# Fourth layer norm laid over the last head set of grouped-query attention, and the exponential biased on ScalarE

## The chip, the cores and the metric

The kernel runs on one core of a Trainium2 chip. The metric is the device time of one execution in microseconds; the median of three runs of the kernel before is 3812.43 us (3810.39 to 3812.64). The core's engines are TensorE (PE, with its weight loads as PEld), VectorE (DVE), ScalarE (ACT), GpSimd (POOL) and SyncE (SP), which here only issues DMAs. Each engine runs its own instructions in order; they are tied together by semaphores.

## The reference

Two decoder layers on `x` of shape 16 x 128 x 512. Only the parts that matter here are shown.

```python
x = x + L0_attn(layernorm(x)); x = x + L0_xattn(layernorm(x), ctx, ctx); x = x + L0_ffn(layernorm(x))
x = x + L1_attn(layernorm(x), w_qkv, w_o, ...)      # grouped-query attention, the stage "gqa"
x = x + L1_xattn(layernorm(x), ctx_512, ...)        # latent attention, the stage "latent"
x = x + L1_ffn(layernorm(x), ...)

# L1_attn: 16 heads in 4 groups of 4, head size 128
q, k = layernorm(q) * w + b, layernorm(k) * w + b   # then rope on both
attn = softmax(causal(q @ k.T / sqrt(128)))
out = (attn @ v) * sigmoid(gate);  return out @ w_o.T

# L1_xattn: 16 heads
q_big = rope((h @ Wq.T) @ w_kc_q);  kv_r = rope(kv_c)
scores = (q_big @ W_qr) @ (kv_r @ W_kr).T;  attn = softmax(scores)
return ((attn @ kv_r) @ w_kc_kv) @ Wo.T
```

## The kernel before

The program is a chain of stages, each a block in which every engine has its own list, with a barrier behind each. `X`, the residual, stays in SBUF as 16 tiles of 128 tokens x 512.

`stage_norm` is the layer norm of all 16 tiles: VectorE takes statistics (`L146`), the root is ScalarE's, VectorE writes the normalised tile `z` (`L1123`), TensorE transposes it in four pieces (`L1156`), ScalarE writes the bf16 high half `zh` (`L1146`) and VectorE the low half `zl` (`L1128`). High and low halves stand for one f32 number in three bf16 products (`split_matmul`, `L1062` to `L1064`).

`stage_gqa` works on 4 sets of 4 heads, and in each on 16 tiles, so on 64 turns. The order on an engine is written out by hand: `staggered` gets a list of (lag, part) and runs, in turn i, every part for tile i minus its lag, in the order of the list, mostly in a hardware loop. TensorE's list begins with the projection of queries (`q`), the output product of the tile four turns back (`wo`), the transposes of the exponentials (`L2030`), keys and values, gate, transposed queries and keys, the transposed output (`L2047`), the product with values, and the scores. VectorE's list is: rotate (`L1969`, `L1972`, five `L1978`), residual (`L1927`), sum of exponentials (`L1938`), statistics of heads (five `L1951` and small ones, then `L1964`, which takes off the mean), low half of the output (`L1922`), reciprocal (`L1942` doubles the sum, `L1944`), maximum (`L1931`) and its subtraction from the scores (`L1934`), and the gating (`L1916` adds 1 to the tanh of half the gate and multiplies, `L1918` multiplies by the reciprocal). ScalarE takes `exp` of what `L1934` wrote (`L1895`) and `tanh` of half the gate (`L1881`). POOL raises the variance to the power -1/2 (`L1858`), multiplies by the sines (two `L1853`) and, in the last 8 tiles of each of the first three sets, splits the next set's weights, a piece per turn, into a high half (`L1755`) and a low half (`L1757`). TensorE starts a set when all 8 pieces are there.

`stage_latent` first runs `stage_latent_prepare`: the context and its rope table are loaded, VectorE rotates the keys (`L2129` to `L2133`), TensorE transposes them (`L2140`), ScalarE copies them out. Then comes `stage_norm` for the fourth norm ("n4"), with the products of weights by head laid beside it: for each of 16 heads `L2196` (latent keys by output weights) and `L2200` (rope weights), high halves on ScalarE (`L2208`, `L2210`) and low halves on VectorE (`L2216`, `L2218`). Its loads are issued at its start (`L2172` to `L2189`). Then the main block runs over 64 units; its first instruction on ScalarE is `L2266`.

## Time and profile before

| | us |
|---|---|
| median of three runs | 3812.43 |
| the profiled execution | 3811.73 |
| its span, first to last instruction | 3810.0 |
| PE busy | 3185.8 |
| DVE busy | 2853.1 |
| POOL busy | 1754.6 |
| ACT busy | 1509.4 |

The grouped-query stage's main block lies from about 1669 to 2531 us of the span, the key preparation and the fourth norm behind it to 2615 us, and the latent main block after that. In the profile a busy TensorE is not one at its peak, and a share of busy time is an average over stages; so the stretches are read one by one.

### The profile page before, as it was taken

Reading aid. Unit: us, or ns where it says so; the run is one execution under the profiler, and the core shown is the slowest. Engines: PE = TensorE matmul, PEld = TensorE weight load, DVE = VectorE, ACT = ScalarE, POOL = GpSimd, SP = SyncE. Lnnn points to the kernel's source line nnn. Section 1 sums busy time; section 2 is a strip of 40 time slices with the busy share of each in tenths; the row PEclk is TensorE's granted clock in tenths of the full one; section 3 lists DMA queues with packets and bytes.
Section 4 is the critical chain, followed back from the end, with each engine's and each line's share of the span. In section 5 each row is a group of like instructions: output and inputs, shape, how many; then the busy total and the mean of one; then the engine's idle time right before and its main releaser. Section 6 shows DMA issues by size and latency. Waiting matters only on the chain. (4 is left out here: it accounts for less than half of the span.)

```text
span 3810.0 us, 61282 instructions
## 1 busy us (share of the span) xinstructions
PE 3185.8 (84%) x17217; PEld 2000.9 (53%) x17442; DVE 2853.1 (75%) x4644; ACT 1509.4 (40%) x2498; POOL 1754.6 (46%) x1168
## 2 busy tenths in 40 slices
PE   3479974799899437669898999958999999978999
PEld 1168842588566424336565665634555555544444
DVE  5779966799777564388889897866878788885555
ACT  3567736677344212023232332324444444432111
POOL 1289942899411035154434253213666666651221
PEclk9689987899899558879999999979999999998999
DMA  3100011000100244220100000021000000000001
GB/s 125 45 1 1 0 45 45 1 0 0 56 23 14 105 176 106 63 82 1 39 0 31 8 0 0 0 59 52 12 11 11 11 11 11 6 20 25 25 25 44
DMA packets 56743, 122.44 MB, mean 32 GB/s; under 512 B 9596, under 2 KB 19308, under 8 KB 53904
## 3 DMA queue, kind: packets, MB, share of 16 engines
q1 hardware_dynamic: 50448, 111.54, 8.5%
q0 software_dynamic: 3920, 8.44, 1.1%
q10 hardware_dynamic: 2288, 1.34, 0.1%
q8 instruction: 49, 0.80, 0.1%
q14 instruction: 38, 0.31, 0.0%
HBM read 100.67 MB, written 20.64 MB: 32 GB/s over the span
## 5 line engine op out<-in xcount | busy, mean ns | idle before, releaser
L709 DVE TENSOR_TENSOR_SCAN X<-wq_in,pair 128x1024 f32<-128x1024 f32 x256 | 562.4, 2264 | 51.0 <-ACT wq_in L674 24.6
L751 POOL TENSOR_TENSOR X<-X,cbc 128x1024 f32<-128x1024 f32 x256 | 540.0, 2140 | 24.0 <-DVE X L709 21.0
L803 PE MATMUL pair<-X,ident_f 128*128 128x256 f32 x2048 | 488.2, 382 | 14.4 <-POOL X L751 14.4
L803 PEld LDWEIGHTS pair<-X,ident_f 128*128 128x128 f32 x2048 | 372.3, 191 | 65.0 <-POOL X L751 19.9
L674 ACT ACTIVATE wq_in<-dt,A 128x508 f32 (+1 forms) x512 | 325.2, 707 | 133.2 <-DVE X L709 132.9
L1858 POOL TENSOR_TENSOR g_rstd<-g_var,minus_half 128x5 f32<-128x5 f32 x64 | 102.2, 1597 | 518.3 <-DVE g_var L1963 518.3
L2331 POOL TENSOR_TENSOR l_A<-l_A,l_B 128x512 f32<-128x512 f32 x192 | 241.6, 1272 | 153.2 <-DVE l_B L2357 153.2
L1062 PE MATMUL pair<-g_wh,g_zh 128*128 (+2 forms) x738 | 255.8, 347 | 26.9 <-POOL g_wl L1757 23.6
L2337 POOL TENSOR_TENSOR l_yl<-l_A,l_yh 128x512 bf16<-128x512 f32 x192 | 222.2, 1158 | 115.3 <-ACT l_yh L2304 114.7
L1063 PE MATMUL pair<-g_wl,g_zh 128*128 (+2 forms) x766 | 266.3, 348 | 1.6
L1064 PE MATMUL pair<-g_wh,g_zl 128*128 (+2 forms) x768 | 267.0, 348 | 0.1
L2366 DVE SCALAR_TENSOR_TENSOR X<-pair,l_rsum,X 128x512 f32 (+1 forms) x256 | 189.8, 744 | 78.8 <-PE pair L1064 78.8
L792 PE MATMUL pair<-b_diag,dtuT 128*128 128x256 bf16 x1024 | 157.0, 277 | 13.7 <-DVE X L709 11.4
L1156 PE MATMUL pair<-ident_f,n_z 128*128 128x128 f32 x256 | 64.6, 403 | 93.1 <-DVE n_z L1123 93.1
L1062 PE MATMUL pair<-ff_zh,ff_wh 128*128 (+1 forms) x351 | 134.4, 383 | 2.0 <-PEq L1079 1.8
L2494 POOL TENSOR_TENSOR ff_wh<-ff_wf,zero 128x1536 bf16<-128x1536 f32 x11 | 30.2, 2748 | 227.8 <-PE pair L1064 227.6
L1063 PE MATMUL pair<-ff_zl,ff_wh 128*128 (+1 forms) x351 | 134.2, 382 | 0.1
L1064 PE MATMUL pair<-ff_zh,ff_wl 128*128 (+1 forms) x351 | 133.9, 381 | 0.1
L2357 DVE TENSOR_TENSOR l_B<-pair,l_tab 128x512 f32<-128x512 f32 x192 | 130.4, 679 | 3.2 <-PE pair L1064 3.2
L2357 DVE TENSOR_TENSOR l_A<-pair,l_tab 128x512 f32<-128x512 f32 x192 | 130.3, 679 | 2.6 <-POOL l_yl L2337 1.6
L792 PEld LDWEIGHTS pair<-b_diag,dtuT 128*128 128x128 bf16 x1024 | 99.6, 99 | 58.0 <-DVE X L709 15.5
L2304 ACT ACTIVATE l_yh<-l_A 128x512 bf16<-128x512 f32 x192 | 119.5, 623 | 25.9 <-POOL l_A L2331 25.8
(411 smaller groups left out, 8162.2 us busy)
## 6 DMA issues: line engine op xcount, KB each, us to landing
g_wf<-in_w_qkv SPq DMA_DIRECT2D x4, 2560.0 KB, 9.0
ff_wf<-in_ff_w SPq DMA_DIRECT2D x11, 768.0 KB, 4.3
cbc<-c_rows SPq DMA_DIRECT2D x8, 1024.0 KB, 7.7
ex_wf<-in_ex_w SPq DMA_DIRECT2D x8, 1024.0 KB, 6.0
l_wf<-in_w_latent SPq DMA_DIRECT2D x16, 512.0 KB, 3.5
ex_kept<-kept_counts SPq DMA_DIRECT2D x7, 1024.0 KB, 7.9
expert_sums<-moe_zeros SPq DMA_DIRECT2D x1, 4864.0 KB, 14.7
w_in_f<-in_w_in SPq DMA_DIRECT2D x1, 4096.0 KB, 13.3
```

What stands on the lines that cost most here:

```text
L674: ins = act.activation(out[:, :, n, 1:], src[:, :, 1:], ACT.Exp, scale=col(at(c.A, i), nq * SN + n))
L709: dve.tensor_tensor_scan(hst[:, k % RING, :], a, PR[k % 2][:], 0.0, ALU.mult, ALU.add).then_inc(h_ready, 1)
L751: g.tensor_tensor(hst[:, k % RING, :], hst[:, k % RING, :], cbc[:, nq, b0 * SN * P:(b0 + 2) * SN * P], ALU.mult).then_inc(hc_ready, 1)
L792: ins = pe.matmul(out[:, :, hh * HP:(hh + 1) * HP], dtuT[:, s, (b0 + b) * 2 + hh, :], bdiag[:, b0 + b, hh, nq * SN:(nq + 1) * SN, :], star ...
L803: ins = pe.matmul(out, c.ident_f[:], src[:, :, n, :], start=False, stop=(nq == NST // SN - 1 and p == 1 and n == SN - 1))
L1062: pe.matmul(out, lh, rh, start=start, stop=False)
L1063: pe.matmul(out, lh, rl, start=False, stop=False)
L1064: return pe.matmul(out, ll, rh, start=False, stop=stop)
L2331: g.tensor_tensor(A[:, n, :], A[:, n, :], B[:, n, :], ALU.add).then_inc(y_ready, 1)
L2337: g.tensor_tensor(yl[:, s * NQC + n, :], A[:, n, :], yh[:, s * NQC + n, :], ALU.subtract).then_inc(yl_ready, 1)
L2357: ins = dve.tensor_tensor(rows(buf[:, chunk, :]), src, repeated(tab[:, which, chunk, :], 4), ALU.mult)
L2366: dve.scalar_tensor_tensor(xt, b_out[j % 2], at(rsum, i % 4)[:, j:j + 1], xt, ALU.mult, ALU.add).then_inc(x_done, 1)
```

## The change

It does four things. In the grouped-query stage the subtraction of the maximum goes: VectorE writes the maximum times -1/sqrt(128), and ScalarE takes the exponential from PSUM head by head with that as its bias. The sigmoid is made as 0.5 tanh + 0.5 in a second pass on ScalarE, so that the doubling of the sum goes and the gating is one operation per head. The fourth norm is taken out of the latent stage: while the last set runs, each finished tile gets its statistics, power, normalisation and two halves, and two transposing DMAs on SP write `zh` and `zl`, which are now one pair of buffers for several stages. The latent stage's loads for the products by head are issued during the grouped-query stage, the key rotation goes to POOL beside the products by head, and the key transposes stand behind the last four heads. Buffers of both stages are pieces of one array, `arena`. In `staggered` an unrolled turn now passes its own number to the conditions.

```diff
-                step(i, i % 2, a)
+                step(i, i % 2, i)
@@ stage_gqa, SP
+                e = latent_early(c)
+                sp.wait_ge(wl_ready, SETS * PIECES)
+                sp.dma_start(e["wqk"], d["w_qk"].rearrange("r (a h) n -> a r h n", a=2)).then_inc(first_l["wqk"], 16)
+                sp.dma_start(e["wk"], d["w_kckv"].rearrange("h k d -> k h d")).then_inc(first_l["wk"], 16)
+                sp.wait_ge(wo_ps, L)
+                sp.dma_start(e["kv"], d["ctx"].rearrange("b t d -> t b d")).then_inc(first_l["kv"], 16)
...
+                for t in range(NT):
+                    sp.wait_ge(nl_ready, t + 1)
+                    for j, ap in enumerate((zh, zl)):
+                        sp.dma_start_transpose(ap[:, :, t * P:(t + 1) * P], zp[:, t % 2 * 2 + j, :]).then_inc(turned[t % 2], 16)
...
@@ POOL
+                def norm_root(i, s):
+                    g.wait_ge(nv_ready, i - L + 1)
+                    g.tensor_tensor(c.rstd[:, s:s + 1], c.var[:, 1, s:s + 1], c.mhalf[:, 0:1], ALU.pow).then_inc(nr_ready, 1)
+                staggered(g, U, [(0, root), (0, sines), (5, norm_root, last_set(5))]
@@ ScalarE
-                    act.activation(at(th, i % 4), b_g, ACT.Tanh, scale=0.5).then_inc(th_ready, 1)
+                    act.activation(at(th, i % 4), b_g, ACT.Tanh, scale=0.5).then_inc(tanh_ready, 1)
...
+                    act.activation(at(th, i % 4), at(th, i % 4), ACT.Copy, scale=0.5, bias=0.5).then_inc(th_ready, 1)
-                    act.activation(ex[:, s, :], ex[:, s, :], ACT.Exp, scale=scale).then_inc(exp_ready, 1)
+                    for h in range(HS):
+                        hh = slice(h * P, (h + 1) * P)
+                        act.activation(ex[:, s, hh], b_s[:, hh], ACT.Exp, bias=nmx[:, s, h:h + 1], scale=scale).then_inc(exp_ready, 1)
+                def norm_high(i, s):
+                    t = i - L
+                    act.wait_ge(nz_ready, t + 1)
+                    wait(act, turned[s], t // 2 * 32)
+                    act.activation(zp[:, 2 * s, :], zr[:, s, :], ACT.Copy).then_inc(nh_ready, 1)
@@ VectorE
-                    dve.scalar_tensor_tensor(o[:], at(th, i % 4), 1.0, b_o, ALU.add, ALU.mult).then_inc(go, 1)
-                    dve.wait_ge(go, i + 1)
-                    dve.tensor_tensor(heads(o[:]), heads(o[:]), spread(at(rsum, i % 4), DH1), ALU.mult).then_inc(o_ready, 1)
+                    for h in range(HS):
+                        hh = slice(h * DH1, (h + 1) * DH1)
+                        dve.scalar_tensor_tensor(o[:, hh], b_o[:, hh], at(rsum, i % 4)[:, h:h + 1], at(th, i % 4)[:, hh],
+                                                 ALU.mult, ALU.mult).then_inc(go, 1)
-                    dve.tensor_tensor(heads(ex[:, s, :]), heads(b_s), spread(mx[:, s, :], P), ALU.subtract).then_inc(sub_ready, 1)
+                    dve.tensor_scalar(nmx[:, s, :], mx[:, s, :], -scale, None, ALU.mult).then_inc(nmx_ready, 1)
-                    dve.tensor_scalar(sm[:, s, :], sm[:, s, :], 2.0, None, ALU.mult).then_inc(sum2, 1)
+                def norm_stats(i, s):
+                    t = i - L
...
+                    dve.bn_stats(c.st[:, s, :], at(c.X, i % NT)).then_inc(ns, 1)
+                    dve.wait_ge(ns, t * 2 + 1)
+                    dve.tensor_copy(c.var[:, 2, s:s + 1], c.st[:, s, 0:1])
+                    dve.bn_aggr(mv, c.st[:, s, :]).then_inc(ns, 1)
+                    dve.wait_ge(ns, t * 2 + 2)
+                    dve.tensor_scalar(c.var[:, 1, s:s + 1], mv[:, 1:2], LN_EPS, None, ALU.add).then_inc(nv_ready, 1)
+                def norm(i, s):
...
+                    dve.tensor_scalar(zr[:, s, :], at(c.X, i % NT), c.var[:, 0, 2 * s:2 * s + 1], c.rstd[:, s:s + 1],
+                                      ALU.subtract, ALU.mult).then_inc(nz_ready, 1)
+                def norm_low(i, s):
+                    dve.wait_ge(nh_ready, i - L + 1)
+                    dve.tensor_tensor(zp[:, 2 * s + 1, :], zr[:, s, :], zp[:, 2 * s, :], ALU.subtract).then_inc(nl_ready, 1)
-                staggered(dve, U, [(1, rotate), (4, residual), (2, total), (0, stats), (3, o_low), (2, recip), (1, shift),
-                                   (2, normalise)], peel=4)
+                staggered(dve, U, [(1, rotate), (4, residual), (2, total), (0, stats), (3, o_low), (2, recip), (7, norm_low, last_set(7)),
+                                   (1, shift), (6, norm, last_set(6)), (5, norm_stats, last_set(5)), (2, normalise)],
+                          peel=4, cuts=NCUTS)
@@ stage_latent, the block ahead of the main one (stage_latent_prepare and the norm "n4" are gone)
+        def _(g):
+            step(g.tensor_tensor(t[:, :, 0:half], kv[:, :, half:], repeated(ktab[:, 1, 0:half], NT), ALU.mult))
+            step(g.tensor_tensor(t[:, :, half:], kv[:, :, 0:half], repeated(ktab[:, 1, half:], NT), ALU.mult))
+            step(g.tensor_tensor(kvr, kv, repeated(ktab[:, 0, :], NT), ALU.mult))
+            step.wait()
+            g.tensor_tensor(flat(kvr), flat(kvr), flat(t), ALU.add).then_inc(kv_ready, 1)
...
+            for h in range(NH2):
+                wait(pe, qkl_ready, h - 1)
...
+                pe.matmul(bank(c, 4 + h % 2), wk[:, h, :], wo[:, h % WO_RING, :], start=True, stop=True).then_inc(c_ps, 1)
+                if h >= NH2 - NB:
+                    if h == NH2 - NB:
+                        pe.wait_ge(kv_ready, 1)
+                    turn(h - NH2 + NB)
```

On VectorE, a turn in which no further statistics of heads follow reads so in the kernel before (`g_ol` is the low half of the output, `g_exp` the shifted scores).

```order
L1922 TENSOR_TENSOR g_ol<-pair,g_oh 128x512
L1942 TENSOR_SCALAR g_sum<-g_sum 128x4
L1944 RECIPROCAL g_rsum<-g_sum 128x4
L1931 TENSOR_REDUCE g_max<-pair 128x4
L1934 TENSOR_TENSOR g_exp<-pair,g_max 128x512
L1916 SCALAR_TENSOR_TENSOR g_o<-g_tanh,pair 128x512
L1918 TENSOR_TENSOR g_o<-g_o,g_rsum 128x512
```

The same turn of the last set in the changed kernel, where every buffer of the stage is called `arena`, and `L2073`, `L2068` and `L2057` to `L2062` are the norm's low half, normalisation and statistics.

```order
L1995 TENSOR_TENSOR arena<-pair,arena 128x512
L2015 RECIPROCAL arena<-arena 128x4
L2073 TENSOR_TENSOR arena<-arena 128x512
L2004 TENSOR_REDUCE arena<-pair 128x4
L2007 TENSOR_SCALAR arena<-arena 128x4
L2068 TENSOR_SCALAR arena<-X,ln_var,ln_rstd 128x512
L2057 BN_STATS ln_stats<-X 128x6
L2059 COPY ln_var<-ln_stats 128x1
L2060 BN_AGGR ln_var<-ln_stats 128x2
L2062 TENSOR_SCALAR ln_var<-ln_var 128x1
L1990 SCALAR_TENSOR_TENSOR arena<-pair,arena 128x128 x4
```

The low half of one tile stands ahead of the maximum, the normalisation and statistics of two others between the maximum and the gating, which is four operations now.

On SP, before, the loads for the products by head stand behind the grouped-query stage (`L1830` ends its block).

```order
L1749 DMA g_wf<-in_w_o 128x4x512
L1830 UNCONDITIONAL_BRANCH
L1095 UNCONDITIONAL_BRANCH
L2172 DMA l_wf<-in_w_latent 128x1024
L2184 DMA l_tab<-in_rope_q 128x768
L2185 DMA l_wk<-in_w_kckv 128x16x128
L2186 DMA l_wqk<-in_w_qk 64x8192
L2189 DMA l_wo<-in_w_lo 128x512 x16
```

After, they stand in its block, ahead of the 32 transposing DMAs, of which the first two are shown.

```order
L1779 DMA arena<-in_w_o 128x4x512
L1877 DMA arena<-in_w_qk 128x1x4096
L1878 DMA arena<-in_w_kckv 128x16x128
L1880 DMA arena<-in_ctx 128x16x128
L1881 DMA arena<-in_rope_kv 128x256
L1882 DMA arena<-in_w_lo 128x8x512
L1886 DMA_TRANSPOSE zh<-arena 128x4x128
L1886 DMA_TRANSPOSE zl<-arena 128x4x128
```

Half of the output weights, the first head's weights and the query table are still loaded in the latent stage.

## Rows read from the trace of the kernel before

**Rows 1.** The page: span; one group of section 5 (columns as in its heading).

```profile
span 3810.0 us, 61282 instructions
...
L751 POOL TENSOR_TENSOR X<-X,cbc 128x1024 f32<-128x1024 f32 x256 | 540.0, 2140 | 24.0 <-DVE X L709 21.0
```

**Rows 2.** Busy time by stretches: us, then busy us (count) of each engine.

```profile
2214.00:2297.00 83.00, 75.56 (x457) 47.49 (x464) 79.51 (x175) 23.52 (x54) 43.74 (x31) 1.00 0.00 0
...
2331.00:2506.00 175.00, 173.90 (x1072) 112.84 (x1092) 145.45 (x407) 56.20 (x126) 49.36 (x42) 1.00 0.00 0
...
2531.20:2615.00 83.80, 45.23 (x208) 28.73 (x208) 54.51 (x92) 30.86 (x55) 0.00 (x0) 0.74 0.44 113
```

**Rows 3.** The same stretches for line L1934 alone, which runs once per tile.

```profile
2114.00:2214.00 100.00, 5.53 (x8) 1.00 0.00 0
2214.00:2297.00 83.00, 4.15 (x6) 1.00 0.00 0
```

**Rows 4.** Timeline of VectorE in a slow tile: start us, us, instruction, [idle before].

```profile
2266.92 0.82 DVE L1964 TENSOR_TENSOR g_raw<-g_raw,g_var 128x640 f32<-128x640 f32 x1
...
2269.40 0.69 DVE L1934 TENSOR_TENSOR g_exp<-pair,g_max 128x512 f32<-128x512 f32 x1
...
2270.72 2.19 DVE L1918 TENSOR_TENSOR g_o<-g_o,g_rsum 128x512 f32<-128x512 f32 x1
2272.83 2.50 DVE L1969 TENSOR_TENSOR g_rc<-g_raw,g_wcos 128x640 f32<-128x640 f32 x1
2275.46 0.82 DVE L1972 TENSOR_TENSOR g_rc<-g_rc,g_rs 128x640 f32<-128x640 f32 x1
2276.42 1.40 DVE L1978 SCALAR_TENSOR_TENSOR g_rot<-g_rc,g_rstd,g_rbias 128x128 f32<-128x128 f32 x5
```

**Rows 5.** Timeline of POOL beside it.

```profile
2267.17 1.60 POOL L1858 TENSOR_TENSOR g_rstd<-g_var,minus_half 128x5 f32<-128x5 f32 x1 [6.31 <-DVE g_var L1963]
...
2270.68 1.68 POOL L1755 TENSOR_TENSOR g_wh<-g_wf,zero 128x896 f32 x1
2272.53 2.12 POOL L1757 TENSOR_TENSOR g_wl<-g_wf,g_wh  x1 [0.17 <-POOL g_wh L1755]
```

**Rows 6.** Lines of VectorE in a fast tile: count, busy us, mean ns, idle before.

```profile
L1969 DVE TENSOR_TENSOR g_rc<-g_raw,g_wcos 128x640 f32<-128x640 f32 x1 | 0.8, 819 | 0.0
...
L1918 DVE TENSOR_TENSOR g_o<-g_o,g_rsum 128x512 f32<-128x512 f32 x1 | 0.7, 692 | 0.0
```

**Rows 7.** Waits from 2200 to 2320 us: us in total, times, longest.

```profile
PE pair L1062 <- POOL g_wl L1757: 7.9, 1, 7.9
```

**Rows 8.** Timeline of VectorE and of ScalarE after the grouped-query stage.

```profile
2530.47 0.69 DVE L1927 TENSOR_TENSOR X<-X,pair 128x512 f32<-128x512 f32 x1 [4.54 <-PE pair L1064]
2539.51 2.29 DVE L2129 TENSOR_TENSOR l_kvr<-lp_kv,lp_tab 128x2048 f32<-128x2048 f32 x1 [8.35 <-DMA lp_tab<-in_rope_kv]
...
2551.39 9.59 DVE L146 BATCH_NORM_STATS2 ln_stats<-X  x16 [5.00 <-PEq L2110]
...
2532.54 0.02 ACT L2119 MOVE_SHAPE lp_kv<-in_ctx  x1 [7.33 <-PEq L137]
...
2615.08 1.33 ACT L2266 ACTIVATE l_wh<-l_wf 128x256 bf16<-128x256 f32 x4 [0.89 <-PEq L1079]
```

**Rows 9.** Timeline of VectorE in the norm ahead of the stage, beside POOL.

```profile
1634.32 1.41 DVE L163 SCALAR_TENSOR_TENSOR ln_var<-ln_var 128x16 f32<-128x16 f32 x1
```

**Rows 10.** Lines of VectorE from 2550 to 2615 us.

```profile
L1123 DVE TENSOR_SCALAR n_z<-X,ln_mean,ln_rstd 128x512 f32 (+1 forms) x16 | 8.6, 541 | 0.1
```

**Rows 11.** Timeline of TensorE in the head products, first and last.

```profile
2574.08 2.05 PE L2196 MATMUL pair<-l_wo,l_wk 128*128 128x512 f32 x2 [8.97 <-DMA l_wo<-in_w_lo]
...
2577.64 1.11 PE L1156 MATMUL pair<-ident_f,n_z 128*128 128x128 f32 x4
...
2582.15 1.02 PE L2196 MATMUL pair<-l_wo,l_wk 128*128 128x512 f32 x2
...
2609.86 1.02 PE L2196 MATMUL pair<-l_wo,l_wk 128*128 128x512 f32 x2
...
2611.67 1.12 PE L2196 MATMUL pair<-l_wo,l_wk 128*128 128x512 f32 x2
```

**Rows 12.** DMA issues to landing: from 2530 us, then one tile's (n_z, 256 KB).

```profile
l_wqk<-in_w_qk SPq DMA_DIRECT2D x1, 2048.0 KB, 20.6
...
l_wk<-in_w_kckv SPq DMA_DIRECT2D x1, 0.5 KB, 11.5
...
DMA to landing us min/median/max: 2.0/2.1/5.6
```

306 lines of the change are left out of this document (163 added, 143 removed).

## The prediction

> **What bounds the kernel now.** I read the page for the span, then busy time by stretches of the grouped-query stage, then single steps of VectorE and POOL in time order, the waits, and last the timeline from that stage's end to the start of the latent stage's main block, for these are the two places that the change touches. The span is 3810.0 us [rows 1], its execution took 3811.73 us, and the median of the runs is 3812.43 us: I sum against 3811.7 and neglect the 0.7 us.
>
> The grouped-query stage works through 4 sets of 16 tiles. It has two paces. In the fast one a tile costs 100/8 = 12.5 us [rows 3], as in nearly the whole last set; from 2331 to 2506 us TensorE is busy 173.90 of 175 us at full clock and VectorE 145.45 [rows 2]: TensorE is the bound. From 2214 to 2297 us a tile costs 83/6 = 13.8 us [rows 3] and VectorE is busy 79.51 of 83 us [rows 2]: there VectorE is the bound. This is where POOL splits the next set's weights, 8 pieces in each of the first three sets, and the single rows say what happens. `L1918` (two operands in SBUF) takes 2.19 us and `L1969` 2.50 us beside POOL's `L1755` and `L1757` [rows 4, 5]. Without POOL beside them the same two take 692 and 819 ns [rows 6]. `L1918` starts at 2270.72 and ends about 0.5 us after `L1755` (2272.36), `L1969` about 0.7 us after `L1757` (2274.65), so each sits until POOL's instruction has ended and then runs at its own length: a lock, not a slowdown. VectorE's operations with an operand in PSUM (`L1934`, 0.69 us while POOL works) are untouched. At the end of a set TensorE waits once 7.9 us for the last piece [rows 7]. After the stage comes an expensive bridge: the last residual ends at 2530.47 + 0.69 = 2531.2, and the latent main block starts at 2615.1 [rows 8]: 83.9 us, in which TensorE is busy 45 us at a mean clock of 0.74 [rows 2].
>
> **The change part by part.**
>
> Exponential and gating, all 64 tiles. VectorE loses `L1934` (0.6 us from start to next start) and the doubling in the reciprocal (0.16 us and a gap of some 0.2); it gains a 128x4 `tensor_scalar`, about 0.2. `L1916` and `L1918` (1.3 us together) become four 128x128 operations with one operand in PSUM; at the pitch of `L1978`, 1.40 us for five [rows 4], that is 1.1 us. So VectorE loses about 1.0 us, and, while POOL splits, also the 1.5 us in which `L1918` waited. ScalarE gains four short exponentials for one of 0.63 us and a second pass over tanh (0.6 us, from its other 128x512 copies); it is busy 56.20 of 175 us [rows 2], and I cost it at nothing: the four end before TensorE needs them, since its list has the projection of one tile and the output product of another, 24 of its longest products, first. If that cover went, 0.5 us per tile would show. In the 12.5 us tiles nothing of all this is worth anything: TensorE's work is the same.
>
> In the slow tiles I rebuild the cycle from the end of `L1964` (time 0, at 2267.74). POOL must do the power (to +1.0), two sines (to +3.0), then the two halves of the piece, 1.67 and 1.74 us net. VectorE reaches `L1969` at about +2.9 (0.6 low half, 0.3 reciprocal, 0.7 maximum, 0.2, 1.1), so it now comes ahead of or between these; `L1969` holds the lock 0.7, `L1972` 0.7 and the five `L1978` have both tensors in SBUF. Whichever order they fall into, POOL's 3.0 + 1.67 + 1.74 and VectorE's 0.7 + 0.7 + 1.4 add up behind one another to about +9.2; residual and sum (1.2) and statistics to the end of `L1964` (2.7) make 13.1 us. The same count for the kernel before gives 13.9 against the 13.83 of the rows. So 13.1 for 13.8: 0.7 us for 7 tiles of three sets = 15 us. Bounds: 0 (nothing, if the lock just moves to other operations) and 21 x 1.35 = 28 us (all at TensorE's pace). The one open point is whether `L1978` waits for POOL. No row has it beside POOL; the nearest has `L163`, of the same kind with two SBUF tensors, at 1.41 us beside a POOL operation, 128x16 only [rows 9], so I take it that it waits. The stop at the set's end keeps its 7.9 us, plus up to 0.9 from `L1969` and `L1972` getting ahead of the last piece: +1 us over three. Together -14.
>
> The Trainium skill (SBUF — State Buffer, the section on who interferes with whom) says that a VectorE instruction with two SBUF inputs shares a port pair with a GpSimd instruction that reads SBUF, that the pair is held for a whole instruction, and that one with at most one SBUF input is free. By that rule 13.1 us per tile stands and the four gating operations stay 0.3 us each beside POOL; without it for `L1978` the sum would be the 12.5 us of the first rival. The rows at `L1918` and `L1934` agree.
>
> Norm laid over set 3. Each tile adds to VectorE statistics (0.60 from 9.59/16 [rows 8]), a copy, an aggregate and a small operation (0.6 with their waits), the normalisation (541 ns [rows 10]) and the low half (0.69, as other 128x512 subtractions [rows 4]): 2.4 us. VectorE has 145.45/14 = 10.4 us of work per tile [rows 2]; minus 1.0 plus 2.4 is 11.8, and with the waits between dependent small ones and the lock, since the low half now falls on POOL's sines (up to 1.0 us) and the added power (1.0 us net) on `L1969`, 12.5 to 13.2. I take 12.8 in 11 tiles: +3 us; bounds 0 and +2 per tile (all lock waits in full), +22.
>
> The end of the stage. The last residual comes 0.5 us later, as the norm stands ahead of the last gating. Behind it one tile after the other goes through: low half 12, norm 13, statistics 14 (2.3 us), then power, norm and statistics (1.0 + 0.5 + 1.2), power and norm again (1.0 + 0.5), ScalarE's copy 0.5, low half 0.7, and some 0.6 of hand-overs: +8.3 us. Then the two transposing DMAs of the last tile, which the trace does not have. From below: a 256 KB tile written with whole rows landed in 2.1 us [rows 12]. From above: the weights `l_wk`, in small pieces, landed in 11.5 us [rows 12]. A tile here is 128 KB, nearer the first; I take 3 us each, one behind the other: 6 us (bounds 2 and 23). In the steady state the 6 us lie beside 12.5 us of a tile, and nothing but ScalarE's copy two tiles later waits for them.
>
> The Trainium skill (DMA: Bandwidth & Descriptors, the section on latency and other measured facts) gives a DMA transpose an effective 261 GB/s; by that the 128 KB would take 0.5 us plus a landing, and the tail an estimated 5 us instead of 6.
>
> The bridge. The whole of the key preparation (2532 to 2551 [rows 8]) and of the norm (16 statistics, 16 transposes) goes; the 16 heads of products stay, now with nothing between them. Per head TensorE needs 1.81 us warm (2609.86 to 2611.67) and 3.56 cold (2574.08 to 2577.64) [rows 11]. TensorE will be cold after a tail of over 15 us; before, the third head's product at 2582.15 was the first at full speed, 1.02 us for 2.05 [rows 11]: 2 heads cold 7.1 + 14 warm 25.3 = 32.5; 16 transposes 1.7; ScalarE's last copies 2.3: 36.5 us. The rotation of the keys moves to POOL: 1024 elements take 2.14 us there [rows 1], so 2.1 + 2.1 + 4.3 + 4.3 = 13 us, hidden by 12 heads (25 us); its VectorE neighbours read PSUM. Barriers and starts as before, 1.4 and 0.9 (2531.2 to 2532.5, and ScalarE's idle time ahead of 2615.1 [rows 8]), plus 0.3: 39 us. The loads (`l_wqk`, 20.6 us before [rows 12]) are taken in during set 3 and hidden by 200 us of it; uncovered they would cost the 9 us in which TensorE waited before [rows 11]. Sum: 0.5 + 8.3 + 6 + 39 = 54 instead of 84: -30 us.
>
> Everything: -14 + 3 - 30 = -41. 3811.7 - 41 = 3771 us.
>
> **The rivals.**
> 1. Slow tiles fall to TensorE's 12.5 us: `L1978` does not wait, 28 us instead of 15. For it: VectorE is rid of 2.5 us. Against: [rows 9]. 3757 us.
> 2. VectorE becomes the bound under the norm: 14.0 us in 11 tiles, +17 instead of +3, for each lock wait delays the maximum and with it the next tile's statistics. For it: only 0.7 us is left of 12.5. Against: TensorE's 9 us between scores and the next rotated queries are slack. 3785 us.
> 3. Slower: the transposing DMAs. The last set starts near 2303 us, so its first low half is ready about 2303 + 7.5 x 12.5 = 2396 us; 16 pairs one behind the other end at 2396 + 16D, and the latent block follows. The main case ends the stage at 2546, so each later microsecond is one on 3771: from an end at 2588, D = 12 us per pair (6 per DMA), the change no longer pays. For it: two-byte elements scattered over partitions, and 11.5 us for small pieces in [rows 12]; against: only 128 KB. At 7 us per DMA, D = 14, the end is 2620: 3844 us.
> 4. The split tiles gain nothing, the lock only moves: 3785 us.
>
> **How the numbers follow.** Main case 0.47, rival 1 0.12, rival 2 0.16, rival 3 0.13, rival 4 0.12 (it shares its time with 2). What a measurement tells from no change is about 0.2%, 7.6 us. Slower: 0.11 of rival 3, whose mild cases (D near 12) make up most of 0.03 for no change; faster 0.86. The range reaches from rival 1 with a short tail (3753) over rivals 2 and 4 with a longer one (3798); the main case's own is 3760 to 3781.
>
> **What would show it.** In the changed profile: fast tiles still 12.5 us, slow ones 13.1, with `L2040` or `L2043` and one of `L2049` carrying the lock waits; the stop before sets 1 to 3 still near 8 us; 12.8 us per tile in the second half of set 3; transposing DMAs landing in 3 us; some 15 us from the last residual to the end of the stage, and 37 us of head products with two cold heads. The forecast is wrong if a transposing DMA takes 6 us or more, if VectorE is full in set 3, or if the head products wait for a load.

## The result, and the profile after

The changed kernel takes 3796.34 us (median of six runs, 3794.23 to 3797.09) against 3811.73 us of the kernel before in the same comparison: a ratio of 0.9957, with a 95% interval of 0.9946 to 0.9967. So it is 15.4 us faster. Forecast were 41 us, 3771 us; the sign was right and the time lies in the range, but the gain is a little over a third of the forecast one.

The two traces are cut at the same events: the first maximum of the grouped-query stage, the first of the last set, the last one, the end of the last residual, the first product by head, and ScalarE's first weight copy of the latent main block.

| stretch, us | before | after | difference | forecast |
|---|---|---|---|---|
| first maximum to that of the last set | 643.6 | 630.2 | -13.4 | -14 |
| to the last maximum | 184.2 | 189.4 | +5.2 | +3 |
| to the end of the last residual | 16.4 | 17.6 | +1.2 | +0.5 |
| to the first product by head | 42.9 | 13.9 | -29.0 | -26.9 |
| to the latent main block | 41.0 | 61.4 | +20.3 | -3.6 |
| all of it | 928.1 | 912.5 | -15.6 | -41 |

(The forecast's bridge of 53.4 us after the last residual is split here at the first product: 8.3 + 6 + 1.7 = 16 ahead of it, 37.4 from it on.) The rest of the program is within 0.5 us of what it was: the latent main block 2 us longer, what follows it nearly 3 us shorter. One row of the table carries the miss.

From the page of the changed kernel, the span:

```profile
span 3794.0 us, 62184 instructions
```

Busy time of the changed kernel by stretches: slow tiles of the third set, all of the last set, the tail behind the last residual, and the block of products by head up to where the clock rises (us; then busy us and count of PE, PEld, DVE, ACT, POOL; granted clock, DMA share, GB/s).

```profile
2231.00:2284.00 53.00, 50.72 (x312) 31.68 (x310) 51.38 (x124) 20.20 (x52) 30.55 (x22) 1.00 0.00 0
...
2317.40:2507.00 189.60, 186.69 (x1149) 118.57 (x1148) 165.51 (x502) 79.32 (x202) 58.12 (x54) 0.99 0.13 35
2524.56:2538.45 13.89, 0.00 (x0) 0.01 (x1) 6.05 (x16) 1.89 (x3) 1.46 (x2) 0.59 0.38 76
2538.45:2595.20 56.75, 56.73 (x134) 30.91 (x135) 18.67 (x30) 16.32 (x30) 13.62 (x4) 0.50 0.16 54
```

The last row is the result. From the first product by head to 2595.2 us TensorE is busy in 56.73 of 56.75 us, and all the time it is granted 0.50, that is 1.2 of its 2.4 GHz. In the kernel before, too, the block began at half clock, but there the third head was at full speed [rows 11]. Here are the same lines of the changed kernel, TensorE's timeline at the start, in the middle and at the end of the block:

```profile
2538.47 1.62 PE L2289 MATMUL pair<-arena 64*128 64x128 f32 x6 [14.63 <-PEq L167]
2540.02 2.07 PE L2294 MATMUL pair<-arena 128*128 128x512 f32 x2
2542.02 1.65 PE L2289 MATMUL pair<-arena 64*128 64x128 f32 x6
...
2567.08 1.65 PE L2289 MATMUL pair<-arena 64*128 64x128 f32 x6
2568.66 2.07 PE L2294 MATMUL pair<-arena 128*128 128x512 f32 x2
...
2593.71 1.06 PE L2281 MATMUL pair<-ident_f,arena 128*128 128x128 f32 x4
2594.70 1.19 PE L2289 MATMUL pair<-arena 64*128 64x128 f32 x6
2595.82 1.12 PE L2294 MATMUL pair<-arena 128*128 128x512 f32 x2
```

A head costs 3.58 us (2567.08 to 2570.66) and nothing stands between the products. Only in the last head, after three groups of key transposes (`L2281`), does the large product run in 1.12 us instead of 2.07.

A slow tile of the changed kernel, VectorE and then POOL beside it:

```profile
2256.99 0.17 DVE L2015 RECIPROCAL arena<-arena 128x4 f32 x1
...
2257.77 0.74 DVE L2007 TENSOR_SCALAR arena<-arena 128x4 f32<-128x4 f32 x1
2258.43 1.12 DVE L1990 SCALAR_TENSOR_TENSOR arena<-pair,arena 128x128 f32<-128x128 f32 x4
2259.46 2.30 DVE L2040 TENSOR_TENSOR arena<-arena 128x640 f32<-128x640 f32 x1
2261.89 2.30 DVE L2043 TENSOR_TENSOR arena<-arena 128x640 f32<-128x640 f32 x1
```

```profile
2255.91 1.60 POOL L1913 TENSOR_TENSOR arena<-arena,minus_half 128x5 f32<-128x5 f32 x1 [5.37 <-DVE arena L2034]
2257.49 1.96 POOL L1908 TENSOR_TENSOR arena<-arena 128x320 f32<-128x320 f32 x2
2259.41 1.67 POOL L1785 TENSOR_TENSOR arena<-arena,zero 128x896 f32 x1
2261.27 2.23 POOL L1787 TENSOR_TENSOR arena<-arena  x1 [0.19 <-POOL arena L1785]
```

Where before `L1918` and `L1969` sat out POOL's two halves of a piece [rows 4, 5], now `L2040` and `L2043` do, 2.3 us each instead of 0.82, and the four gating operations (`L1990`) take 1.12 us beside POOL. That is the forecast picture. New is `L2007`: a 128x4 operation that takes 0.17 us with POOL idle (at 2507.69 in the trace) and 0.74 here, beside POOL's sines; the reciprocal of the same size takes 0.17 beside POOL's power, and 0.17 beside its sines too (at 2391.90).

### The profile page after: what moved, and what is told of

Same layout as the page of the kernel before. It is cut to its first block and busy times, and to the rows that moved or that the text cites. A ratio compares the mean times of both kernels' runs of the same rounds, so it can differ in the third digit from the quotient of the medians.

```text
span 3794.0 us, 62184 instructions
## 1 busy us (share of the span) xinstructions
PE 3216.1 (85%) x17378; PEld 2004.7 (53%) x17378; DVE 2807.8 (74%) x4744; ACT 1577.3 (42%) x2750; POOL 1781.7 (47%) x1188
## 5 line engine op out<-in xcount | busy, mean ns | idle before, releaser
L1092 PE MATMUL pair<-arena 128*128 128x512 bf16 (+1 forms) x960 | 364.8, 380 | 6.6 <-DVE arena L1995 2.3
L1093 PE MATMUL pair<-arena 128*128 128x512 bf16 (+1 forms) x960 | 364.6, 380 | 0.0
L1094 PE MATMUL pair<-arena 128*128 128x512 bf16 (+1 forms) x960 | 364.5, 380 | 0.0
L1913 POOL TENSOR_TENSOR arena<-arena,minus_half 128x5 f32<-128x5 f32 x64 | 103.2, 1613 | 482.8 <-DVE arena L2034 482.8
L2415 POOL TENSOR_TENSOR arena<-arena 128x512 f32<-128x512 f32 x192 | 241.6, 1272 | 152.8 <-DVE arena L2441 152.8
L1092 PE MATMUL pair<-arena,zh 128*128 (+2 forms) x768 | 268.1, 349 | 25.7 <-POOL arena L1787 23.4
L2421 POOL TENSOR_TENSOR arena<-arena 128x512 bf16<-128x512 f32 x192 | 222.2, 1158 | 116.9 <-ACT arena L2388 116.7
L1093 PE MATMUL pair<-arena,zh 128*128 (+2 forms) x768 | 268.4, 349 | 0.0
L1094 PE MATMUL pair<-arena,zl 128*128 (+2 forms) x768 | 268.1, 349 | 0.0
L2441 DVE TENSOR_TENSOR arena<-pair,arena 128x512 f32<-128x512 f32 x384 | 250.7, 682 | 6.3 <-PE pair L1094 4.6
L2450 DVE SCALAR_TENSOR_TENSOR X<-pair,arena,X 128x512 f32 (+1 forms) x256 | 190.5, 746 | 79.8 <-PE pair L1094 78.4
L1094 PEld LDWEIGHTS pair<-arena 128*128 128x128 bf16 (+1 forms) x960 | 94.1, 98 | 113.8 <-issue 1.0
L1092 PEld LDWEIGHTS pair<-arena 128*128 128x128 bf16 (+1 forms) x960 | 94.4, 98 | 109.7 <-issue 4.7
L1093 PEld LDWEIGHTS pair<-arena 128*128 128x128 bf16 (+1 forms) x960 | 94.1, 98 | 98.7 <-issue 1.6
L1092 PE MATMUL pair<-zh,ff_wh 128*128 (+1 forms) x352 | 134.1, 381 | 1.8 <-PEq L1109 1.8
## 6 DMA issues: line engine op xcount, KB each, us to landing
w_in_f<-in_w_in SPq DMA_DIRECT2D x1, 4096.0 KB, 13.5
```

Source lines behind the costliest of these rows:

```text
L1092: pe.matmul(out, lh, rh, start=start, stop=False)
L1093: pe.matmul(out, lh, rl, start=False, stop=False)
L1094: return pe.matmul(out, ll, rh, start=False, stop=stop)
L2415: g.tensor_tensor(A[:, n, :], A[:, n, :], B[:, n, :], ALU.add).then_inc(y_ready, 1)
L2421: g.tensor_tensor(yl[:, s * NQC + n, :], A[:, n, :], yh[:, s * NQC + n, :], ALU.subtract).then_inc(yl_ready, 1)
L2441: ins = dve.tensor_tensor(rows(buf[:, chunk, :]), src, repeated(tab[:, which, chunk, :], 4), ALU.mult)
```

## The experiments

All were compared with the kernel before on the same chip; their own medians are set against the changed kernel's 3796.3 us, and the stretches of their traces against the table above. In these comparisons the kernel before came out between 3810.4 and 3816.6 us, so a few microseconds between the medians of two of them say nothing by themselves; the stretches do. "Dead work" writes to banks that nobody reads.

### The first term alone

The kernel before with the part of the diff that concerns `exp`, `tanh`, `shift`, `recip` and the gating; no norm in the last set, no early loads.

> The kernel before (3811.7 us) with only the exponential biased on ScalarE, the sigmoid's second pass and the gating in one operation per head; the norm, the key preparation and the loads stay where they were. Theory of the first term: all of what the first three sets gained comes from here. The fourth set begins 13.5 us earlier, as in the changed kernel (2330.6 against 2317.5 less 0.4), slow tiles 13.05 us, the last set at 12.5: 3798 us. Rival (the lock only moves, and the gain of the sets is due to the new placing of buffers): 3812 us.

Measured: 3795.6 us (3794.4 to 3797.6), ratio 0.9950 (0.9933 to 0.9967). The first three sets take 630.1 us, the last maximum comes 184.1 us later, the bridge is as before. The first theory holds: all 13.5 us of the sets come from here. The median is lower than the 3798 by 2 us, about what these medians scatter. And this part alone is as fast as the whole change: what the rest of it, the norm in the last set and the shorter bridge, gained as it stands is 2 us by the stretches and nothing by the medians.

### Transposes beside the products

```diff
+            def company(g):
+                for j in range(4):
+                    pe.transpose(bank(c, g)[:, j * P:(j + 1) * P], c.ident_f[:], c.ident_f[:])
             for h in range(NH2):
+                if h < NH2 - NB:
+                    company(h % 4)
```

> The changed kernel (3796.3 us), with four transposes of the identity laid ahead of each of the first 12 heads of the head products, as the kernel before had four of the norm's there. They are dead work. In the changed kernel TensorE is busy without a gap from 2538.45 to 2595.2 us and is granted only half clock, 3.58 us per head. Theory A (the products alone leave the clock down, and what the norm's transposes did beside them was to lift it): the clock rises some 7 to 10 us after the first head, as before; 2.5 heads at 4.43 us, 13.5 at 2.3 and 3 us at the end make 45 us for the block instead of 61.4: about 3780 us. Theory B (the clock comes back only some 60 us after it fell, whatever stands in the block): all of it stays at half clock and the 12 groups cost 0.86 us each: 3806 us.

Measured: 3775.9 us (3773.8 to 3776.8), ratio 0.9898 (0.9882 to 0.9915). The block takes 41.9 us instead of 61.4. The stretches of this kernel:

```profile
2537.90:2543.30 5.40, 5.36 (x16) 3.45 (x16) 0.58 (x2) 1.09 (x2) 5.37 (x3) 0.50 0.01 2
2543.30:2575.00 31.70, 31.70 (x161) 20.57 (x161) 16.92 (x27) 14.57 (x27) 8.25 (x2) 1.00 0.31 96
```

More work, 20 us less time. Theory B is out, A stands: full clock 5.5 us after the first transposes (2543.49).

### The key transposes earlier, with no work added

```diff
-                if h >= NH2 - NB:
-                    if h == NH2 - NB:
+                if 4 <= h < 4 + NB:
+                    if h == 4:
                         pe.wait_ge(kv_ready, 1)
-                    turn(h - NH2 + NB)
+                    turn(h - 4)
```

> The changed kernel with the key transposes beside heads 4 to 7 instead of 12 to 15, no work added; the last 8 heads have products alone. Theory A1 (transposes lift the clock, and once up it holds under the products alone): rise some 10 us after head 4 begins, then 1.81 us per head: 14.3 + 8.9 + 4.6 + 14.5 + 3 = 45 us instead of 61.4, about 3780 us. Theory A2 (they lift it, and it falls again when they stop): 5 to 8 us gained, about 3790 us. Theory B (a fixed time after the fall): 3796 us, rise at about 2595 us as before the edit.

Measured: 3779.2 us (3777.4 to 3781.5), ratio 0.9909 (0.9893 to 0.9926); block 44.3 us. The clock rose at 2556.8, 1.5 us after the first group of transposes began (2555.29), and stayed full through the eight heads behind them:

```profile
2552.00:2556.60 4.60, 4.60 (x13) 2.90 (x14) 1.69 (x3) 1.64 (x3) 0.00 (x0) 0.50 0.24 61
...
2561.00:2575.00 14.00, 14.00 (x63) 7.80 (x61) 8.55 (x14) 7.49 (x14) 0.00 (x0) 1.00 0.12 39
```

A1: the products alone do not lift the clock, but in these eight heads they do not let it fall either.

### TensorE kept busy through the tail

```diff
+                pe.wait_ge(rq, U)
+                for j in range(116):
+                    pe.transpose(b_q[:, j % 4 * P:(j % 4 + 1) * P], c.ident_f[:], c.ident_f[:])
```

> The changed kernel with 116 transposes of the identity behind TensorE's last output product, so that it is busy through the tail of the grouped-query stage (from 2524 to about 2537 us, where it idled); nothing is added beside the heads. Dead work. Theory A1 (the clock holds under the products once it is up): the block begins at full clock and takes 16 x 1.81 + 4 x 0.45 + 3 = 34 us instead of 61.4, about 3769 us. Theory A2 (the products alone let it fall): it begins at full clock, falls within the block, and the gain is under 10 us, about 3788 us. If the tail stays at half clock in spite of the transposes: 3796 us.

Measured: 3794.2 us (3791.7 to 3798.7). The tail ran at full clock (0.99 from 2526.5 to 2542.6), but TensorE stopped for 3.0 us ahead of the first head, and 1 us into the block the clock was half, to 2598.4. That looked like A2, against the run before it; the stop was the other candidate, so it was shortened:

> The changed kernel with 130 transposes of the identity in the tail instead of 116 and nothing beside the heads (dead work). With 116 of them TensorE stopped for 3.0 us ahead of the first head, and the clock, full until then, was half from 1 us into the block on; but in the run with the key transposes beside heads 4 to 7 it stayed full through heads 8 to 15, which had none. Theory A1 (the products alone don't lift the clock but hold it; what lost it was the stop): the stop is now about 1.5 us, and if that is short enough the block takes 34 us instead of 61.4: about 3769 us. Theory A2 (the products alone let it fall): 3795 us, with the clock half from the first microseconds of the block.

Measured: 3794.6 us (3792.8 to 3796.6). The stop was 1.47 us, and it went the same way:

```profile
2526.00:2538.30 12.30, 12.30 (x114) 12.15 (x112) 4.96 (x13) 1.89 (x3) 1.45 (x2) 1.00 0.59 87
2539.86:2540.90 1.04, 1.04 (x7) 0.92 (x8) 0.00 (x0) 0.10 (x1) 1.04 (x1) 1.00 0.00 0
2540.90:2595.50 54.60, 54.60 (x128) 29.05 (x128) 18.57 (x30) 16.20 (x30) 12.57 (x4) 0.50 0.18 56
```

So a tail at full clock is worth nothing if the heads come next. That leaves two readings: the stop brings the clock down, whatever follows, or the first heads do behind a stop. For them 64 transposes in one run were laid ahead of the first head, once without the fill and once with it:

```diff
+            for j in range(64):
+                pe.transpose(bank(c, j // 4 % 4)[:, j % 4 * P:(j % 4 + 1) * P], c.ident_f[:], c.ident_f[:])
             for h in range(NH2):
```

> The changed kernel (3796.3 us) with 64 transposes of the identity in one run ahead of the first head, nothing beside the heads, no fill of the tail (dead work). They follow one another without a stop into the first head. Theory A1 (products with 64 rows do not lift the clock but hold it, if nothing stops ahead of them): it rises within the transposes, which then take some 10 us, and holds: 10 + 16 x 1.92 + 1.8 + 3 = 45.5 us for the block instead of 61.4, 3781 us. Theory A2 (at the head of the block they let it fall): 10 + about 60, 3805 us.

Measured: 3779.2 us (3778.8 to 3784.7), ratio 0.9912 (0.9896 to 0.9929). The clock rises at 2542.6 within the transposes and stays up through all 16 heads:

```profile
2536.99 9.92 PE L2285 MATMUL pair<-ident_f 128*128 128x128 f32 x64 [14.63 <-PEq L167]
2546.84 0.93 PE L2292 MATMUL pair<-arena 64*128 64x128 f32 x6
2547.70 1.13 PE L2297 MATMUL pair<-arena 128*128 128x512 f32 x2
2548.76 0.93 PE L2292 MATMUL pair<-arena 64*128 64x128 f32 x6
```

> The same with the 130 transposes in the tail as well, which keep the clock full to a stop of 1.5 us. Theory S (the stop brings the clock down some 1 to 2 us later, whatever follows): half clock 1 us into the 64 transposes, which lift it again, and then as without the fill. Theory H (it was the first heads that brought it down): full clock through the transposes, 7 us for them, and a fall, if any, only behind them. By A1 and H: 7 + 35.5, 3778 us; by A2: 3803 us.

Measured: 3779.3 us (3777.5 to 3781.1). The granted clock is full from the tail over the stop (1.53 us, ahead of 2541.77) and through the heads; the 0.99 of the first row is its left edge, where the clock had just risen:

```profile
2525.30:2541.77 16.47, 14.94 (x134) 14.41 (x132) 6.73 (x16) 1.89 (x3) 1.48 (x3) 0.99 0.35 65
2541.77:2548.88 7.11, 7.11 (x65) 6.94 (x65) 0.00 (x0) 0.00 (x0) 7.11 (x3) 1.00 0.00 1
2548.88:2583.00 34.12, 32.49 (x145) 18.60 (x144) 19.98 (x32) 18.82 (x36) 6.54 (x2) 1.00 0.30 89
```

A1 and H: the stop of 1.5 us does not end the full clock here. Put right behind such a stop (1.47 us), the heads with their 64-row products lost it after 1.1 us and did not get it back by themselves; behind 7 us of transposes the same heads keep it. That is one traced execution of each kernel, and it holds for a stop of this length only: one of 2.4 us follows below. As a cure it is not the best: the transposes cost 7 to 10 us of what they give.

### How much company, and of what kind

Two transposes in place of four (`range(2)`):

> The changed kernel with two transposes of the identity ahead of each of the first 12 heads, where the run with four of them rose to full clock 5.4 us after the first head, held it, and took 3775.9 us. Theory A (some company beside the products lifts and holds the clock, and two are enough): 12 x 0.22 us less than with four: 3773 us. Theory A' (two are too few): most of the block at half clock, 12 x 0.43 us on top of the changed kernel: 3801 us, or something between.

Measured: 3796.3 us as median of seven runs, of which six lie between 3795.0 and 3797.9 and one at 3780.1; the profiled one has half clock to 2592.4. A' is the nearer: two are on the edge, in six runs of seven too few. The run at 3780.1 left no trace; that its clock rose early is a guess from its time.

In each of the first 12 heads the product of line `L2294` once more instead of transposes:

```diff
+                if h < NH2 - NB:
+                    pe.matmul(bank(c, h % 4), wk[:, h, :], wo[:, h % WO_RING, :], start=True, stop=True)
```

> The changed kernel; in each of the first 12 heads the 128x512 product in f32 is done a second time into an idle bank, in place of any transposes (dead work). TensorE is as busy as before. Theory A-any (any more work on TensorE beside the heads lifts the clock): 2.5 heads at 5.6 us, then 2.8 us each: 53 us for the block instead of 61.4, about 3788 us. Theory A-kind (what lifts it is the kind of work, transposes, and not how much there is): half clock throughout, 12 x 2.0 us on top: 3820 us.

Measured: 3781.5 us (3781.4 to 3783.2), ratio 0.9921 (0.9905 to 0.9938); full clock 5.6 us after the first head began, block 47.9 us. Transposes have nothing special: more work in which all 128 rows of the array are in use does it. That put the six small products of a head (`L2289`, `64*128` in the rows) under suspicion.

### The small products over all 128 rows

```diff
-                w = wqk[rows, h % (NH2 // 2), :]
+                w = wqk[:, h % (NH2 // 2), :]
```

> The changed kernel, in which the small products of each head (six of 128 columns) contract over all 128 partitions of the weights instead of the head's 64, so that the combined query weights are wrong sums of two heads; number and length of the instructions are the same, and nothing else is changed. Theory C (it is the half-filled array in these products that keeps the clock down): it rises within some 10 us, the block takes 39 us instead of 61.4: 3774 us. Theory D (the many short products with a weight load each keep it down, filled or not): half clock to 2595 us, 3796 us.

Measured: 3766.7 us (3764.7 to 3769.2), ratio 0.9881 (0.9865 to 0.9898). Theory C. This kernel adds sums of two heads, so its results are not the reference's. TensorE's timeline, with as many instructions as before and the same columns:

```profile
2542.48 1.62 PE L2289 MATMUL pair<-arena 128*128 128x128 f32 x6 [14.63 <-PEq L167]
2543.89 1.91 PE L2294 MATMUL pair<-arena 128*128 128x512 f32 x2
2545.60 1.49 PE L2289 MATMUL pair<-arena 128*128 128x128 f32 x6
2546.88 1.53 PE L2294 MATMUL pair<-arena 128*128 128x512 f32 x2
2548.24 0.83 PE L2289 MATMUL pair<-arena 128*128 128x128 f32 x6
2548.91 1.02 PE L2294 MATMUL pair<-arena 128*128 128x512 f32 x2
2549.77 0.83 PE L2289 MATMUL pair<-arena 128*128 128x128 f32 x6
```

The third head runs at full clock, without any company, and the block takes 31.5 us, 7.5 less than this theory expected: a head costs 1.53 us here (2548.24 to 2549.77), while with 64 rows it cost 1.92 us at full clock in the run with the early key transposes and in the one with the 64 ahead of the heads (2546.84 to 2548.76 above).

Whether a kernel that adds up only what the reference asks for can have this was the next question. The second operand of the small products is laid out again with zeros in the half that belongs to the other head:

```diff
+            for r, h0, h1 in PARTS:
+                own = slice(r * DR2, (r + 1) * DR2)
+                act.activation(padded[own, h0:h1, :], wqk[own, h0 - 8 * r:h1 - 8 * r, W_QK:], ACT.Copy).then_inc(pad_copy, 1)
...
+                dve.memset(padded[(1 - r) * DR2:(2 - r) * DR2, h0:h1, :], 0.0).then_inc(pad_zero, 1)
...
-                w = wqk[rows, h % (NH2 // 2), :]
+                w = wqk[:, h % (NH2 // 2), :]
...
-                    ins = pe.matmul(bank(c, 6 + h % 2)[:, a * P:(a + 1) * P], w[:, a * P:(a + 1) * P], w[:, W_QK:], start=True, stop=True)
+                    ins = pe.matmul(bank(c, 6 + h % 2)[:, a * P:(a + 1) * P], w[:, a * P:(a + 1) * P], padded[:, h, :], start=True, stop=True)
```

> The changed kernel, whose small products of each head contract over all 128 partitions, the other half of the second operand being zeros that VectorE and ScalarE lay down at the block's start (three short pieces each, the first some 0.5 us ahead of the first product); all results are those of the changed kernel. With sums over both halves the clock rose 5.2 us after the first head and the block took 31.5 us for 61.4. Theory E (rows in use count, zeros too): the same, plus 0.5 to 1.5 us at the start: 3767 to 3768 us. Theory F (products with zeros count as idle): half clock to the end of the block, 3797 us.

Measured: 3767.2 us (3765.6 to 3770.6), ratio 0.9886 (0.9870 to 0.9903); the block 31.4 us, its start 0.5 us later. Busy time of this kernel's block:

```profile
2536.77:2541.70 4.93, 4.93 (x15) 3.71 (x16) 2.78 (x4) 3.01 (x5) 4.93 (x3) 0.50 0.11 18
2541.70:2568.00 26.30, 23.98 (x130) 16.38 (x128) 17.71 (x30) 17.98 (x34) 8.18 (x2) 1.00 0.35 112
```

Theory E: rows that hold zeros do as well.

### VectorE in the last set

```diff
-                staggered(dve, U, [(1, rotate), (4, residual), (2, total), (0, stats), (3, o_low), (2, recip), (7, norm_low, last_set(7)),
-                                   (1, shift), (6, norm, last_set(6)), (5, norm_stats, last_set(5)), (2, normalise)],
+                staggered(dve, U, [(1, rotate), (4, residual), (6, norm, last_set(6)), (2, total), (0, stats), (3, o_low), (2, recip),
+                                   (7, norm_low, last_set(7)), (1, shift), (5, norm_stats, last_set(5)), (2, normalise)],
```

> The changed kernel with four transposes beside 12 heads (3775.9 us), and in VectorE's list the normalisation of the overlaid norm moved from behind the maximum to behind the residual. In the changed kernel it takes 1.14 us there beside POOL's sines instead of 0.54, and VectorE is busy without a gap at 12.8 us per tile. Theory of the lock (this wait alone makes the last set slower than TensorE's pace): it takes 0.54 us, a tile 12.5 us instead of 12.78, over 10 tiles 3 us: 3773 us. Rival (the added work fills VectorE anyway, another operation takes up the wait): 12.8 us stays, 3776 us.

What it rests on, the changed kernel from 2407 to 2507 us (count, busy us, mean ns), and then this run from 2411 to 2511 us:

```profile
L2068 DVE TENSOR_SCALAR arena<-X,ln_var,ln_rstd 128x512 f32 x8 | 9.1, 1140 | 0.9 <-issue 0.9
...
L2073 DVE TENSOR_TENSOR arena<-arena 128x512 bf16<-128x512 f32 x8 | 5.3, 662 | 0.0
```

```profile
L2073 DVE TENSOR_TENSOR arena<-arena 128x512 bf16<-128x512 f32 x8 | 6.9, 866 | 0.0
...
L2068 DVE TENSOR_SCALAR arena<-X,ln_var,ln_rstd 128x512 f32 (+1 forms) x9 | 4.9, 544 | 0.0
```

Measured: 3776.9 us (3773.2 to 3779.4), where the run without the new order had 3775.9: by the time alone, the rival. The trace says otherwise. The normalisation fell from 1.14 to 0.54 us (0.2 of it came back at `L2073`, which now meets POOL at times), the last set's maxima take 185.2 us instead of 189.4, and the last residual comes 15.1 us after the last maximum instead of 17.6: 6.7 us, twice the 3 expected: the steady pace gave only 1.2 of it (12.56 us per tile for 12.74), the last interval between maxima 3.0 (9.8 us for 12.8) and the drain behind it 2.5. Behind it they were nearly lost again: the tail is 1 us longer, the clock rose 14.8 us after the first transposes, not 5.5, and the block took 46.2 us instead of 41.9. Why it rose later the runs do not say.

With the tail filled as well:

> The changed kernel with three edits: the normalisation in VectorE's list behind the residual (last set 6.7 us shorter in the trace of that run), four transposes beside each of the first 12 heads, and 130 transposes in the tail (dead work). With the first two alone the clock rose only 14.6 us after the first head: 3776.9 us. Theory A1 and A2 both: company holds what the tail brings, 16 heads at 2.3 and 3 us make 40 us instead of 61.4: 3768 us. If a stop ahead of the block costs the clock again: 3776 us.

Measured: 3771.8 us (3770.3 to 3776.1), half clock until 2544.7, 10.3 us after the first transposes, in spite of the fill; block 44.1 us: between the two. The tail is longer in this order, and TensorE stopped for 2.44 us behind the fill:

```profile
2517.57 14.36 PE L2157 MATMUL pair<-ident_f 128*128 128x128 f32 x130
2534.36 1.05 PE L2289 MATMUL pair<-ident_f 128*128 128x128 f32 x4 [2.44 <-PEq L167]
```

The first four transposes already take 1.05 us, the length at half clock (0.60 at full), before any product of 64 rows has run: a stop of this length ended the full clock whatever followed, where one of 1.5 us did not. The expectation's second case, a stop that costs the clock again, is what came. And without the company:

> As the run with three edits, but without the transposes beside the heads. Theory A1: 3796.3 - 6.7 - 27 = 3763 us, the fastest. Theory A2: half clock in the block, 3789 us.

Measured: 3783.5 us (3783.2 to 3784.2), half clock to 2583.3, block 58.7 us. Neither figure was met, A2's was nearer: the heads follow a stop, of 1.96 us, as with the fill alone. The cut stretches are 7.9 us shorter than the changed kernel's; the medians differ by 12.9. Of the other 5 us the trace has 1.6 ahead of the first cut and 2.3 behind the last, where the kernels are the same.

With the filled rows the order should pay in full:

> The same with the normalisation behind the residual in VectorE's list, which by the trace of that run takes 6.7 us off the last set. Theory E: 3761 us. If the rise of the clock comes later there, as it did with that order and the transposes beside the heads (14.6 us instead of 5.4): 3766 us. Theory F: 3790 us.

Measured: 3760.4 us (3759.6 to 3762.3), ratio 0.9865 (0.9848 to 0.9881), block 30.8 us, full clock 4.0 us after the first head began: theory E, and no late rise. It beats both kernels: 51 us under the one before, 36 under the changed one.

### The transposing DMAs doubled

```diff
+                    for j in range(2):
+                        sp.dma_start_transpose(spare[:, t % 2 * 2 + j], zp[:, t % 2 * 2 + j, :]).then_inc(turned[t % 2], 16)
```

> The changed kernel (3796.3 us) with two more transposing DMAs per tile, of the same sources into a dead place, behind the two it has; the buffers come free only after all four. Theory of the issue pitch (one follows the other after 1.27 us, as the trace of the changed kernel shows, and lands 2.4 us after its issue): nothing in the steady state; in the last four tiles, which come 2.6 us apart, the queue falls behind, 2.5 us per tile: the stage ends 10 us later, 3806 us. My forecast's price (3 us each, one behind the other): 6 us more per tile for those that come closer together, at least 18 us: 3814 us or more. If they only overlap: 3797 us.

Measured: 3804.5 us (3802.1 to 3809.1, ten runs). The first product by head comes 24.4 us after the last residual instead of 13.9: 10.5 us, the first theory's 10. The median is only 8.1 us higher, as the block behind it came out 1.7 us shorter. The last set is unchanged at 189.4 us. In the changed kernel the last four of these DMAs stand so on SP's queue:

```profile
2530.37 1.24 SPq L1886 DMA_TRANSPOSE zh<-arena  x1
2531.66 1.27 SPq L1886 DMA_TRANSPOSE zl<-arena  x1
2532.99 1.24 SPq L1886 DMA_TRANSPOSE zh<-arena  x1
2534.27 1.27 SPq L1886 DMA_TRANSPOSE zl<-arena  x1
```

## Why the prediction was right and wrong

**The split tiles: size right, one lock elsewhere.** Forecast -14 us, measured -13.4, and -13.5 with this part alone. A split tile costs 12.96 to 13.07 us where 13.1 were reckoned. The lock waits sit at `L2040` and `L2043`; the prediction had given one of them to `L2049`, which never ran beside POOL, so whether an operation of its kind waits, the premise of rival 1, stays open; the 12.5 us of that rival did not come. TensorE's waits for the last piece came to 23.4 us over three sets (23.6 before), while the interval between the maxima across each of them grew by 0.95 us. Two things cancelled, so the closeness of the sum is in part luck: the first two of six split tiles run at 12.5 us, probably because TensorE starts with some slack, and `L2007`, costed at 0.2, waits 0.5. The Trainium skill (SBUF — State Buffer, the section on who interferes with whom) lists `tensor_scalar` among the operations that can take the shared pair even with one input in SBUF; `L2007` beside POOL (0.74 for 0.17) and `L2068` (1.14 for 0.54) agree with it. The prediction gave the rule for one SBUF input as if it had no exception, and so costed `L2007` and `L2068` as free beside POOL.

**The norm over the last set: mechanism right in the main, size short.** 12.74 us per tile in its second half against 12.8 forecast. But the term counted only tiles at TensorE's pace. The last interval before the drain, 9.2 us in the kernel before, was 12.8 too, since VectorE is the bound to the end: +3.6 us that the term lacked. It named the low half as what waits for the sines; it was the normalisation. Moving that one operation took 6.7 us off. Rival 2 had the right bound and the wrong price: VectorE is full, at 12.74 us, not 14.0, and a full VectorE was one of the prediction's own signs of being wrong. TensorE's busy time can't tell the bound here:

```profile
2410.00:2490.00 80.00, 80.00 (x497) 50.93 (x496) 75.37 (x225) 34.07 (x89) 25.27 (x24) 1.00 0.10 20
```

It is busy in 80.00 of 80 us although each tile takes 0.24 us more than its 12.5; what tells is that moving one operation of VectorE brought the pace down to 12.56.

**The tail: path right, the DMAs priced too high.** From the last residual's end (2524.56) to the last low half (2532.96) 8.4 us against 8.3. The transposing DMAs cost 3.8 us for the two, not 6, which hid 2.1 us of the last set's miss: each lands 2.4 to 2.5 us after its issue, and the second issues 1.27 us behind the first instead of waiting for it. Rival 3 needed 12 us for a pair to turn the sign; a pair takes 2.6 us of the queue. The figure of 261 GB/s from the Trainium skill (DMA: Bandwidth & Descriptors, latency and other measured facts), 0.5 us for 128 KB, doesn't show either: the pitch of 1.27 us is 103 GB/s.

**The products by head: wrong, and it is the step "2 heads cold 7.1 + 14 warm 25.3 = 32.5".** That count was read off a block in which four transposes of the norm stood behind each of the first 14 heads, and was then applied to one from which the change takes them away. The rows that would have warned were there: [rows 11] shows `L1156` between the products. Without them 15 of 16 heads ran at half clock: 61.4 us for 37.4, 24 of the 25 us that were missed. Even at full clock a head without transposes beside it takes 1.92 us, not the 1.81 read off before (1.5 us over 14 heads). None of the four rivals was this one, and none of the three signs of being wrong. The runs show: with the transposes back, or the key transposes moved, or more f32 products of full height, or the small products at 128 rows, the clock rises, in five of the runs 5.1 to 5.6 us after such work begins, in others after 1.5, 4.0, 10.3 or 14.8 us, and why these differ stays open; and once it is up and transposes stand right ahead, the same products keep it. The Trainium skill (TensorE: Matmul & The Clock Gate, Part 1) has it that the low level is the default and that activity releases it. The trace agrees where transposes stand beside the heads, and not where TensorE was busy in 56.73 of 56.75 us with the products alone and got the low level throughout. How many rows a product uses stands in its row of the timeline (`64*128`), not in the busy time.

Of the whole: -13.4 for -14, +6.4 for +3.5, 13.9 for 16, 61.4 for 37.4.

## What to carry to other kernels

When a step is read off at a certain clock, ask what else TensorE did there, and whether the change takes it away: transposes that look like a burden may be what lifts the clock. The products over 64 of 128 rows cost twice here, by half clock and by a longer head even at the full one; padding them with zeros to 128 rows cost 0.5 us at the start and made the kernel 29 us faster. And on VectorE put the operations that can lock against GpSimd where GpSimd is idle: one entry of the order was worth 6.7 us in the kernel with the padded products (and nothing in the one with transposes beside the heads, where the clock rose later).

## What the runs showed of the hardware that was not expected

- TensorE busy without a gap for 56.7 us at 1.2 GHz, in f32 products of which six of a head's eight instructions use 64 rows; with 128 rows, zeros among them, full clock after 4.0 to 5.4 us.
- At full clock a head of six 64-row and two 128-row instructions takes 1.92 us, with all of them at 128 rows 1.53 us; at half clock 3.58 and 3.12 us (2536.77 to 2539.89 in the padded run). Why the height changes the time of the same number of columns was not tried apart from this.
- A stop of 1.5 us did not end the full clock when transposes followed it, and 1.1 us into these products it was gone; after a stop of 2.4 us it was half from the first transposes on.
- One and the same kernel (two transposes per head) ran at 3780 us once and at 3795 to 3798 us six times: a program can have two times.
- A 128x4 `tensor_scalar` of VectorE waits for GpSimd (0.74 us for 0.17), a reciprocal of the same size beside GpSimd's power or its sines does not (0.17).
- A transposing DMA of 128 KB within SBUF occupies the issuing queue for 1.2 to 1.3 us and lands 2.4 to 2.5 us after its issue.
